# A causal mask added by TensorE, and extra work moved within the steps, in a two-layer attention and mixture-of-experts kernel

## What was changed

VectorE's masked maxima become plain ones: TensorE adds the mask to the diagonal block of a piece by a second product, identity (bf16) times mask (bf16, 128x128), into the same bank. For the second chunk of queries the maxima of the two key halves are joined when the set is split. Within a step, the score products now come after the step's other work at the same place; the transposition of the maxima moves from the middle of its step to the end, its row load to the step after; the transposition of a finished set moves forward into the step. Some table entries move by a few steps. In the start, constants and clearing are rearranged, and ScalarE issues the packing of expert weights one expert at a time over steps instead of all at first. The step tables change as below.

```diff
-TILE0 = -9
+TILE0 = -11
-COMBINE = tuple(a + 2 for a in GATHER)
-OT = (18, 50)
-Y = (20, 22, 51, 52)
-STORE = (48, 53)
+COMBINE = tuple(a + 3 for a in GATHER)
+OT = (17, 49)
+Y = (21, 29, 50, 51)
+STORE = (46, 52)
+PACK0, ATTENTION1, ORDER, PACK1 = -40, 1, (-35, 10), 4
...
# SyncE, step
-                for n, q in at_step(g, TURN):
+                for n, q in at_step(g - 1, TURN):
                     load_maxima(q, n)
...
# ScalarE, program
+            act.wait_ge(consts, 1)
+            act.activation(scratch[:], half[:, 0:1], ACT.Exp)
             for g in PROGRAM:
                 step(g)
+                if 0 <= g - PACK0 < E:
+                    pack_expert(0, g - PACK0)
+                if g == ATTENTION1:
+                    load_attention()
+                if 0 <= g - PACK1 < E:
+                    pack_expert(1, g - PACK1)
...
# VectorE, maximum
-                if b < (t + 1) * P:
-                    dve.tensor_reduce(rmax0[:, col:col + 1], src, AX_X, ALU.max).then_inc(mx_read, 1)
-                else:
-                    if a:
-                        dve.wait_ge(mx_read, mx_done("max", q, n, k - GH * HT))
-                    dve.tensor_tensor_reduce(
-                        out=src, in0=src, in1=mask[:, BANK - (b - a):BANK], op0=ALU.add,
-                        op1=ALU.max, scale=1.0, scalar=rmax0[:, col:col + 1] if a else LOWEST,
-                        accum_out=rmax[:, n % 2, col:col + 1]).then_inc(mx_read, 1)
+                dst = rmax0[:, col:col + 1] if b < (t + 1) * P else rmax[:, n % 2, col:col + 1]
+                dve.tensor_reduce(dst, src, AX_X, ALU.max).then_inc(mx_read, 1)
...
# VectorE, split_maxima
-                link(dve.tensor_scalar(mrest[:], rmax[:, n % 2], -1.0, None, ALU.mult))
-                link(dve.tensor_copy(mparts[:, 0:m], mrest[:]))
-                link(dve.tensor_tensor(mrest[:], mrest[:], mparts[:, 0:m], ALU.subtract))
-                dve.tensor_copy(mparts[:, m:2 * m], mrest[:]).then_inc(msplit_ready, 1)
+                if n >= NG:
+                    link(dve.tensor_tensor(rmax[:, n % 2], rmax[:, n % 2], rmax0[:], ALU.max))
+                link(dve.tensor_scalar(mparts[:, 0:m], rmax[:, n % 2], -1.0, None, ALU.mult))
+                dve.scalar_tensor_tensor(out=mparts[:, m:2 * m], in0=rmax[:, n % 2], scalar=-1.0, in1=mparts[:, 0:m],
+                                         op0=ALU.mult, op1=ALU.subtract).then_inc(msplit_ready, 1)
...
# TensorE, maxima
-                pe.matmul(bk[:, 0:b - a], qs[0:STACK, n % NG, j, t % HT * P:(t % HT + 1) * P],
-                          keys[0:STACK, j, 0:b - a], start=True, stop=True).then_inc(mx_full, 1)
+                diagonal = b == (t + 1) * P
+                mm = pe.matmul(bk[:, 0:b - a], qs[0:STACK, n % NG, j, t % HT * P:(t % HT + 1) * P],
+                               keys[0:STACK, j, 0:b - a], start=True, stop=not diagonal, skip_group_check=diagonal)
+                if diagonal:
+                    mm = pe.matmul(bk[:, b - a - P:b - a], identb[:], mask[:], start=False, stop=True,
+                                   skip_group_check=True)
+                mm.then_inc(mx_full, 1)
...
# TensorE, step
                 for j in range(GH):
                     for piece in work[j:j + 1]:
                         maxima(*piece)
-                    if unit(g):
-                        scores(*unit(g), j)
-                    if j == 0 and tile_hidden(g):
-                        hidden(*tile_hidden(g))
-                    if j == 1:
-                        for n, q in at_step(g, TURN):
-                            turn_maxima(q, n)
+                    if j == 2:
                         for (c, k), q in at_step(g, XT):
                             turn_x(q, c, k)
...
-                    if j == 2 and tile_out(g):
+                    if j == 3 and tile_out(g):
                         expert_out(*tile_out(g))
+                    if unit(g):
+                        scores(*unit(g), j)
+                    if j == 0 and tile_hidden(g):
+                        hidden(*tile_hidden(g))
+                    if j == 2:
+                        for q, n in set_ended(g):
+                            turn_set(q, n)
+                for n, q in at_step(g, TURN):
+                    turn_maxima(q, n)
                 if unit(g - 1):
                     attend(*unit(g - 1))
-                for q, n in set_ended(g):
-                    turn_set(q, n)
```

More of the change, by code:

```diff
@@ L81 @@
 NPICK = 2 * NT
[L84 to L89, removed]
+STATS = {0: (-46, -45), 1: (-40, -39)}
+DEVIATIONS = {0: -44, 1: -38}
+NORMALISE = {0: (-43, -42), 1: (-37, -36)}
+XT = {(0, 0): -41, (0, 1): -40, (1, 0): -35, (1, 1): -34}
+VALUES = (-39, -38, -37, -36, -33, -32, -31, -30)
+GATES = -29
 GATE_PLACES = [0, 2, 3] + list(range(8, 19)) + list(range(24, 36))
 GATE_ROWS = GATES + 5
-SCATTER = tuple(-20 + a // 2 for a in range(NPICK))
-PROJ = {(0, 0): -27, (0, 1): -25, (0, 2): -23, (0, 3): -21, (1, 0): -19, (1, 1): -17, (1, 2): -15, (1, 3): -13}
+SCATTER = tuple(-21 + a // 2 for a in range(NPICK))
+PROJ = {(0, 0): -28, (0, 1): -26, (0, 2): -20, (0, 3): -18, (1, 0): -12, (1, 1): -10, (1, 2): -4, (1, 3): -2}
 LOAD_Q = (-19, -15, -8, 0, 4, 8, 12, 16)
-LOAD_K = (-19, -15, -8, 0, -8, 0, 24, 32)
-TILE0 = -9
+LOAD_K = (-19, -15, -8, 0, -6, 1, 24, 32)
+TILE0 = -11
 GATHER = tuple(38 + a // 2 for a in range(NPICK))
-COMBINE = tuple(a + 2 for a in GATHER)
-OT = (18, 50)
-Y = (20, 22, 51, 52)
-STORE = (48, 53)
-LOAD_X = (-46, -41)
+COMBINE = tuple(a + 3 for a in GATHER)
+OT = (17, 49)
+Y = (21, 29, 50, 51)
+STORE = (46, 52)
+LOAD_X = (-48, -42)
 END = max(STORE) + 1
+PACK0, ATTENTION1, ORDER, PACK1 = -40, 1, (-35, 10), 4
 BEGIN = min(STATS[0])
@@ L181, in uses @@
                 mx["max", q, n, k] = len(mx)
-            if unit(g):
-                st["unit", *unit(g), j] = len(st)
-            if j == 0 and tile_hidden(g):
-                st["hidden", *tile_hidden(g)] = len(st)
-            if j == 1:
-                for n, q in turns:
-                    mx["turn", q, n] = len(mx)
+            if j == 2:
                 for (c, k), q in at_step(g, XT):
@@ L196, in uses @@
                     mx["y", q, b] = len(mx)
-            if j == 2 and tile_out(g):
+            if j == 3 and tile_out(g):
                 st["out", *tile_out(g)] = len(st)
-        for q, n in set_ended(g):
-            mx["set", q, n] = len(mx)
+            if unit(g):
+                st["unit", *unit(g), j] = len(st)
+            if j == 0 and tile_hidden(g):
+                st["hidden", *tile_hidden(g)] = len(st)
+            if j == 2:
+                for q, n in set_ended(g):
+                    mx["set", q, n] = len(mx)
+        for n, q in turns:
+            mx["turn", q, n] = len(mx)
         for c, q in at_step(g, OT):
@@ L246, in attention_moe_kernel @@
         attn = sb("attn", [P, KD, BANK])
-        wqk_raw = [m[:].rearrange("p a b -> p (a b)").rearrange("p (m k n) -> p m k n", m=2, k=KD) for m in (attn, otok)]
-        gateT = sb("gateT", [P, 2, T])
-        mask = sb("mask", [P, BANK], BF16)
+        wqk_raw = [m[:].rearrange("p a b -> p (a b)").rearrange("p (m k n) -> p m k n", m=2, k=KD) for m in (otok, attn)]
+        gateT = sb("gateT", [GR, 2, T])
+        mask = sb("mask", [P, P], BF16)
         ident = sb("ident", [P, P])
@@ L259, in attention_moe_kernel @@
         rmax0 = sb("rmax0", [P, GH * HT])
-        mrest = sb("mrest", [P, GH * HT])
+        scratch = sb("scratch", [P, 1])
         mparts = sb("mparts", [P, MROWS * GH * HT], BF16)
@@ L344, in attention_moe_kernel @@
         waits_passed = sem("waits_passed")
-        mask_clear = sem("mask_clear")
         k_ones = sem("k_ones")
@@ L504, in _ @@
             for c in range(2):
[L505 to L508, removed]
+                sp.dma_start(xg_dram[c].rearrange("(p r) d -> p r d", p=P),
+                             ys[:, 0].unsqueeze(1).broadcast_to([P, NTILE, D])).then_inc(slots_clear, 16)
             for g in PROGRAM:
@@ L527, in scatter @@
                 if a == 0:
-                    pool.wait_ge(slots_clear, 2 * 2 * 16)
+                    pool.wait_ge(slots_clear, 2 * 16)
                     pool.wait_ge(slots_ready, q + 1)
@@ L571, in _ @@
             pool.memset(half[:], -0.5)
-            pool.memset(mask[:], 0.0).then_inc(mask_clear, 1)
+            pool.memset(ys[:, 0], 0.0).then_inc(cleared, 1)
             for m in (ident, identb):
@@ L578, in _ @@
                                pattern=[[-1, P]], channel_multiplier=1).then_inc(consts, 1)
-            pool.memset(probs[:], 0.0).then_inc(cleared, 1)
-            for m in (v, gateT, gate, earlier, before):
-                link(pool.memset(m[:], 0.0))
[L582 to L599, removed]
+            for b in range(2):
+                pool.memset(v[:, b, :, H * VW:VROW], 0.0)
+                sums_col = v[:, b, :, 0:H * VW].rearrange("p t (h d) -> p t h d", d=VW)[:, :, :, DH:VW]
+                pool.memset(sums_col, 1.0)
```

(88 more changed lines are left out.)

## The program it belongs to

```python
xn = _layernorm(x)
x = x + attention0(xn, Wq, Wk, Wv, Wo) + experts0(xn, W_gate, b_gate, W1, b1, W2, b2)   # W1, relu, W2
xn = _layernorm(x)
x = x + attention1(xn, Wq, Wk, Wv, Wo, bo) + experts1(xn, We, be, Wg, bg)               # one product

# attention, per head:
scores = scale * einsum('bhtd,bhsd->bhts', Q, K)
scores = where(s > t, -inf, scores)          # causal
p = exp(scores - max(scores, axis=-1))
out = einsum('bhts,bhsd->bhtd', p, V) / sum(p, axis=-1)
```

## Where the time went without the edit

| what | value |
|---|---|
| time, median of 3 runs | 3574.14 us (3566.19 to 3575.89) |
| time of the profiled execution | 3571.21 us |
| its span | 3569.5 us |
| TensorE busy | 3151.6 us, 88% |
| VectorE busy | 2413.1 us, 68% |
| ScalarE busy | 2016.9 us, 57% |
| GpSimd busy | 1034.4 us, 29% |
| chain that ended last | TensorE 71%, VectorE 14%, issue 6%, DMA 3% |
| plain maxima on VectorE | 1024 of 683 ns (512 columns) |
| masked maxima on VectorE | 2048 of 555 or 510 ns on average, and 2048 accumulator reads of 141 ns |
| weight load of a maxima product | 99 ns |
| TensorE busy between 1000 and 1856 us | 201, 198, 189 and 191 us in four stretches of 214 us |

### One profiled run, no edit

The page is one execution under the profiler, slowest core; times in us unless marked ns, Lnnn a source line. Parts: engine busy times, 40 slices in busy tenths (PEclk is TensorE's granted clock), DMA queues, the critical chain, the costliest instruction groups (busy, mean ns, idle before and its releaser), DMA issues.

```text
span 3569.5 us, 62128 instructions
## 1 busy us (share of the span) xinstructions
PE 3151.6 (88%) x19184; PEld 1639.0 (46%) x19184; DVE 2413.1 (68%) x7450; ACT 2016.9 (57%) x4953; POOL 1034.4 (29%) x1241
## 2 busy tenths in 40 slices
PE   2698998989899898998989999898998989989898
PEld 1354543435355454443436455453444545434343
DVE  3576667766676676767766776676766767667674
ACT  1366655555556566655556556555555666655555
POOL 2214133141412314233141421414233141331512
PEclk9799999999999999999999999998999999999998
DMA  7636454263654636345264553525445364442632
GB/s 202 175 115 187 123 154 126 84 180 96 170 155 124 183 103 183 104 126 156 80 190 133 178 143 111 171 80 164 131 122 170 120 179 132 148 132 77 176 107 72
DMA packets 310088, 496.18 MB, mean 139 GB/s; under 512 B 52992, under 2 KB 221184, under 8 KB 309248
## 3 DMA queue, kind: packets, MB, share of 16 engines
q1 hardware_dynamic: 276128, 417.56, 40.4%
q0 software_dynamic: 24576, 67.14, 6.2%
q10 hardware_dynamic: 9056, 7.49, 1.0%
HBM read 344.42 MB, written 152.84 MB: 139 GB/s over the span
## 4 chain that ended last, share of the span: by engine, by line
PE 71%; DVE 14%; issue 6%; DMA 3%; ACT 2%; ACTq 2%; POOL 1%; another core or an unknown queue 1%; SPq 0%; DVEq 0%; POOLq 0%
PE po L1067 14%; PE pmx L1017 13%; PE pst L1002 11%; PE pst L1051 9%; PE pmx L1135 5%; PE pst L1036 4%; PE pst L1146 3%; PE pmx L1104 3%; DVE rmax L778 3%; DVE pmx L782 3%; PE pst L1025 3%; PE pmx L1101 2%; PE pmx L1085 2%; PE pst L1073 2%; ACTq L606 2%
## 5 line engine op out<-in xcount | busy, mean ns | idle before, releaser
L638 ACT ACTIVATE probs<-pst 128x512 f32<-128x512 f32 (+3 forms) x3072 | 1416.1, 495 | 842.8 <-PE pst L1002 724.6
L550 POOL TENSOR_SCALAR_AFFINE_SELECT probs<-probs 128x512 f32<-128x512 f32 x512 | 331.4, 647 | 2005.8 <-ACT probs L638 2002.8
L1017 PE MATMUL pmx<-k_first,qs 96*128 96x512 bf16 (+2 forms) x2048 | 697.7, 352 | 134.2 <-issue 55.6
L778 DVE TENSOR_REDUCE rmax<-pmx 128x1 f32<-128x512 f32 x1024 | 661.5, 683 | 130.5 <-PE pmx L1017 121.9
L1002 PE MATMUL pst<-qs,k_first 98*128 98x512 bf16 (+3 forms) x2048 | 705.2, 350 | 14.6 <-DMA qs<-mT 12.9
L1067 PE MATMUL po<-probs,v 128*32 128x512 f32 (+3 forms) x6144 | 680.3, 516 | 8.4 <-ACT oraw L667 3.9
L782 DVE CUSTOM_DVE_ANT_0 pmx<-pmx,mask,rmax 128x128 f32<-128x128 f32 (+3 forms) x1024 | 538.6, 555 | 164.0 <-PE pmx L1017 138.1
L782 DVE CUSTOM_DVE_ANT_0 pmx<-pmx,mask 128x128 f32<-128x128 f32 (+3 forms) x1024 | 486.6, 510 | 211.7 <-PE pmx L1017 178.2
L1017 PEld LDWEIGHTS pmx<-k_first,qs 96*128 96x128 bf16 x2048 | 202.3, 99 | 432.1 <-issue 167.4
L1017 PE MATMUL pmx<-k_second,qs 96*128 96x128 bf16 (+3 forms) x1024 | 306.1, 302 | 32.3 <-DVE otok L882 18.4
L1002 PE MATMUL pst<-qs,k_second 98*128 98x512 bf16 (+3 forms) x1024 | 300.6, 303 | 2.9 <-ACT probs L638 2.9
(11 more groups left out here) (113 smaller groups left out, 3622.0 us busy)
## 6 DMA issues: line engine op xcount, KB each, us to landing
wt<-w_tiles SPq DMA_DIRECT2D x184, 513.0 KB
qk_parts<-parts SPq DMA_DIRECT2D x256, 192.0 KB
xg<-x_slots SPq DMA_DIRECT2D x368, 128.0 KB
y_slots<-ys SPq DMA_DIRECT2D x368, 128.0 KB
wt<-w_tiles SPq DMA_DIRECT2D x184, 256.0 KB
qs<-qk_parts SPq DMA_DIRECT2D x128, 192.0 KB, 3.8
qs<-qk_parts SPq DMA_DIRECT2D x128, 128.0 KB, 3.7
k_first<-qk_parts SPq DMA_DIRECT2D x64, 192.0 KB, 4.2
```

Of the source, the lines that this page charges most:

```text
L550: pool.affine_select(out=tri, in_=tri, compare_op=ALU.is_ge, fill=0.0, base=0, pattern=[[0, GH], [1, P]], channel_multiplier=-1).then_inc( ...
L638: act.activation(probs[:, u % 2, j, 0:w], ps[:, 0:w], ACT.Exp, scale=DH ** -0.5).then_inc(st_read, 1)
L778: dve.tensor_reduce(rmax0[:, col:col + 1], src, AX_X, ALU.max).then_inc(mx_read, 1)
L1017: pe.matmul(bk[:, 0:b - a], qs[0:STACK, n % NG, j, t % HT * P:(t % HT + 1) * P], keys[0:STACK, j, 0:b - a], start=True, stop=True).then_in ...
```

## On the chip

Run time went up by 3.2%.

The changed kernel takes 3682.4 us (median of 9 runs, 3668.8 to 3696.2) against 3567.9 us for the kernel before (10 runs, 3555.1 to 3575.9): a ratio of 1.0323, 95% interval 1.0301 to 1.0344. It is 115 us slower, where 3523 us was forecast, and it lies above the range, which ended at 3595 us.

The account below looks back on a forecast made before the run. TensorE, busy for 88% of the span, was taken to bound the kernel. Gains of 208 us against costs of 133 us for the mask and 32 us for late rows, rounded to -50, gave 3523 us, between 3450 and 3595.

Parts of the forecast that it names:

- the mask: On TensorE: 2048 added products of 128 columns at 0.065 us each cost about 133 us on the engine that sets the end.
- VectorE's relief: Plain maxima take 289 us of accumulator reads off VectorE, so most of TensorE's 69 us of bank waits should go.
- the start: TensorE stood 39 us on the first turned x; spreading the packing of expert weights over steps was put at 30 us gained.
- the maxima rows: In the second chunk of queries, rows loaded a step later add about 0.5 us at 64 sets, 32 us.
- The moved transpositions: The transposition of the maxima, moved to the step's end, should hardly wait; it had waited 109 us for VectorE's split.
- The rival that was named: Mask weight load exposed (203 us), rows 1 us late at 64 sets (64 us): about 3633 us; chance of slower 0.23.

## Afterwards

### Why the prediction was wrong

**The main cause is a line that the prediction did not price: the new place of the projections.** The change spreads the eight projections of a run over a longer stretch, from 28 to 2 steps ahead of its first scores instead of 27 to 13. The prediction added up the mask, VectorE's relief, the start and the maxima rows (-43 us, which it rounded to -50), and gave the moved table entries no term. With the projections and the two key loads that follow from them put back, and all else of the change kept, the kernel took 3489.8 us instead of 3682.4 us: the entries cost 193 us, more than the whole loss of 115 us. Without them the change would have been 2.4% faster than the kernel before.

**How they cost it.** The profile with the new places, against the one with them put back, shows 147 us more idle time of TensorE and 61 us more busy time for the same 21232 products, at a granted clock of 0.947 against 0.967. Part of it is shown: stores of the projections come into the same steps as loads of keys and queries that are needed two steps later, and ahead of them in SyncE's order. TensorE stood 3.17 us for such keys at one place, its granted clock then read 0.87 and 0.79, and a score product took 0.63 us instead of 0.38. With only these loads issued ahead of the stores the kernel took 3629.0 us, 53 us less.

How the other 140 us arise is not settled, but where they stand is. With the loads first TensorE still idles 106 us longer than with the projections back (335 against 229 us), and by the 48 steps of a run (one layer of one batch) 62 us of this lie in steps 33 and 34 and 23 us in steps 41 and 42. In steps 33 and 34 VectorE and ScalarE stood 127 us for reports of finished products from TensorE, where with the projections back they stood not at all. At one such place the reports came 3 to 5 us after the recorded ends of the products. Why they come late there stays open.

**The mask product: right mechanism, price too high.** It was put at 0.065 us each, 133 us, all on the engine that sets the end. Starts are 0.06 us apart, as forecast. But 2048 of them added 52.5 us in the old order (3516.9 to 3569.4 us) and 60 us in the new one (3622.7 to 3682.4 us): TensorE was busy 100 us more in the old order, and idle 53 us less. That an engine busy for 88% pays for each new column in full was wrong, in the change's favour: idle time, above all the wait for VectorE's split of the maxima (85 to 46 us), took half of them in.

**VectorE's relief: a gain of about that size, but not where it was expected.** Most of the 69 us that maxima products waited for banks were to go. Plain maxima without the mask product brought the old kernel from 3567.4 to 3516.9 us, 50 us. Yet the waits for these banks rose there, from 69 to 81 us; what fell was the wait for the split (109 to 85 us) and TensorE's busy time (3151.6 to 3122.8 us). That the sizes agree is luck. With the mask product on top it took 3569.4 us, so the exchange of the mask between the engines alone is worth nothing either way (ratio 0.9998, 0.9974 to 1.0022). In the new order the same relief brought nothing (3612.9 us with the mask on VectorE, 3622.7 us without any mask): TensorE's idle time fell from 411 to 393 us, but its busy time rose from 3203.5 to 3231.0 us at a granted clock of 0.934 instead of 0.946. In the changed kernel 35 of the 69 us remain, and projections wait 34 us for the same banks, where they had waited 1.6 us.

**The moved transpositions, the start and the late rows.** The wait of the transposition of the maxima for the split went, as forecast, from 109 to 2 us. The transposition of a finished set, which moved too and had no term, waits 48.5 us where it had waited 0.7 us. The wait for the first turned x fell by 25 us, but 15 us of that came back as a longer wait for the first gathered tokens, so the 30 us were too many. The late maxima rows cost 12 us more (12.9 to 24.7 us), not 32. Together these moves were the useful part: with the mask on TensorE, the old order took 3569.4 us, and the new order, start and tables with the projections where they had been took 3489.8 us, 80 us less.

**The rival that was named was not it either.** It had the weight load of the mask exposed and the rows late by 1 us at each of 64 sets. The products stand 0.06 us apart, and the rows cost 25 us in all.

### What to carry to other kernels

A table that says in which step work is done also says which transfers share a queue and a moment: price every moved entry by what its stores and loads stand ahead of, and when the load behind them is needed. Here TensorE was busy for nine tenths, and short new work was paid for only by half, as waits near it took in the rest; a new wait was paid for twice when the clock fell behind it. When a change bundles several moves, a run that puts one of them back is worth more than any sum: here two lines held 193 us and hid a gain of 2.4%. And sum the waits by the step of the schedule: that showed where the loss stood when the totals by releaser did not.

### What the runs showed of the hardware

Equal work took unequal busy time. Two kernels with the same 19184 products, which differ in order, start and tables, were busy for 3122.8 us at a mean granted clock of 0.965 and for 3231.0 us at 0.934, with about the same idle time (398 and 393 us). A busy time of TensorE can be compared between kernels only with the clock beside it.

The end of a product in TensorE's rows is not always when the engines that wait for it learn of it. At one place seven products that end between 1162.7 and 1165.0 us were reported to VectorE and ScalarE between 1167.88 and 1168.16 us. The profile calls such waits "remote"; they are up to 8.0 us long and 66 to 241 us in sum in five of the kernels, and all of these ended within 0.1 us of an update of a TensorE semaphore. An instruction that comes late to VectorE or ScalarE would not look so. What holds the reports back is not known; at that place the DMA engines were busy for 95% of the time.
